# Four graph layers on one core: the order of two steps on VectorE, and where two small TensorE steps stand between the sums

### Which function is being tuned?

```python
x = _layernorm(x + _L0_gnn_ref(x, adj, W_stack))    # two attention layers
x = _layernorm(x + relu(A_norm @ x @ W))             # block 1: A = adj + I, scaled on both sides
x = _layernorm(x + relu((adj/deg) @ x @ Wn.T + bn + x @ Ws.T + bs))          # block 2
x = _layernorm(x + adj @ (relu(adj @ (x @ W1) + b1) @ W2) + b2)              # block 3
```

### Which lines change?

In VectorE's slot `residual` of tile p moves ahead of `rows_lo` of tile pp. In `body` the 28 steps, spread evenly over the 48 chunks before, are now taken after the first and third chunk of every tile, and after all four chunks of tiles 8 and 10. Their number and order stay. Both hold for blocks 1 and 2.

```diff
                         p, pp = before(b, u), before(b, u, 2)
                         if ep:
                             total(*p)
+                        if ep:
+                            residual(*p)
                         if fin:
                             rows_lo(*pp)
                         if ep:
-                            residual(*p)
                             norm(*p)
                         if fin:
                             self_term(*pp)
...
-                    parts, total = NCH * (NT - BANKS), 2 * (NT - 2)
                     for t in range(BANKS, NT):
                         for c in range(NCH):
                             chunk(k, c, t)
-                            if project:
-                                n = NCH * (t - BANKS) + c
-                                steps((n + 1) * total // parts - n * total // parts)
+                            if project and (c % 2 == 0 or t in (BANKS + 4, BANKS + 6)):
+                                steps(1)
```

### Where does the old version spend its time?

The page is one execution under the profiler, slowest core; times in us unless marked ns, Lnnn a source line. Parts: engine busy times, 40 slices in busy tenths (PEclk is TensorE's granted clock), DMA queues, the critical chain, the costliest instruction groups (busy, mean ns, idle before and its releaser), DMA issues.

```text
span 735.0 us, 13241 instructions
## 1 busy us (share of the span) xinstructions
PE 719.0 (98%) x3984; PEld 613.1 (83%) x3984; DVE 481.4 (66%) x1111; ACT 337.3 (46%) x785; POOL 324.6 (44%) x346
## 2 busy tenths in 40 slices
PE   8999999999999999999999999999999999989995
PEld 7888888888888888888888888888777687779985
DVE  3767777777776664655755755754677848875366
ACT  4666565665656455365465465451222412221121
POOL 1157676676766316454454454384664000003200
PEclk9999999999999999999999999999999999999998
DMA  7042424324242201732231232246862222210012
GB/s 271 29 144 93 166 87 144 113 101 156 86 153 76 111 18 58 166 119 74 87 128 71 86 128 72 86 103 126 194 171 87 72 64 66 66 44 2 1 44 74
DMA packets 63139, 72.39 MB, mean 98 GB/s; under 512 B 36336, under 2 KB 56432, under 8 KB 58992
## 3 DMA queue, kind: packets, MB, share of 16 engines
q1 hardware_dynamic: 63088, 71.78, 31.3%
HBM read 46.60 MB, written 16.78 MB: 86 GB/s over the span
## 4 chain that ended last, share of the span: by engine, by line
PE 93%; DVE 3%; issue 1%; ACT 1%; POOL 1%; DMA 0%; SPq 0%; DVEq 0%; POOLq 0%; ACTq 0%
PE scores L1901 39%; PE ob L1901 29%; PE tb L1901 11%; PE tb L2070 7%; PE xb L1901 3%; PE tb L2014 1%; DMA self_term_scratch<-rst 0%; PE tb L1920 0%; PE xb L2095 0%; PE xb L1949 0%; POOL adjr L648 0%; SPq L477 0%; DVE xt_l L1222 0%; PE scores L2371 0%; DVE zb L1611 0%
## 5 line engine op out<-in xcount | busy, mean ns | idle before, releaser
L671 POOL TENSOR_TENSOR prob<-prob,arow 128x512 f32<-128x512 f32 x128 | 191.9, 1521 | 145.9 <-ACT prob L875 145.8
L1901 PE MATMUL ob<-val,stationary 128*128 128x512 f32 x960 | 186.7, 344 | 0.0
L1901 PEld LDWEIGHTS ob<-val,stationary 128*128 128x128 f32 x960 | 146.7, 189 | 18.4
L1222 DVE TENSOR_TENSOR stationary<-tb,stationary 128x512 fp32r<-128x512 f32 x128 | 85.4, 687 | 57.3 <-ACT stationary L776 56.1
L1901 PE MATMUL scores<-wst_h,whs_h 128*128 128x512 f32 x256 | 102.6, 401 | 0.0
L1901 PE MATMUL scores<-wst_h,whs_l 128*128 128x512 f32 x256 | 100.0, 390 | 0.0
L1901 PE MATMUL scores<-wst_l,whs_h 128*128 128x512 f32 x256 | 99.8, 390 | 0.0
L1319 DVE TENSOR_REDUCE row_values<-scores 128x1 f32<-128x512 f32 x128 | 85.9, 683 | 13.5 <-PE scores L1901 12.0
L776 ACT ACTIVATE stationary<-tb 128x512 fp32r<-128x512 f32 x128 | 72.9, 595 | 42.4 <-PE tb L2070 40.9
L875 ACT ACTIVATE prob<-scores,row_values 128x512 f32<-128x512 f32 x128 | 86.8, 690 | 11.4 <-DVE row_values L1326 11.4
L2070 PE MATMUL tb<-ident,prob 128*128 128x128 f32 x512 | 71.7, 272 | 0.0
(11 more groups left out here) (227 smaller groups left out, 1191.7 us busy)
## 6 DMA issues: line engine op xcount, KB each, us to landing
arow<-in_adj SPq DMA_DIRECT2D x32, 1024.0 KB, 5.2
adjacency_halves<-arow SPq DMA_DIRECT2D x16, 512.0 KB, 3.0
features_scratch<-xs SPq DMA_DIRECT2D x32, 128.0 KB, 1.9
xres<-features_scratch SPq DMA_DIRECT2D x32, 128.0 KB, 2.1
keep<-in_x SPq DMA_DIRECT2D x4, 512.0 KB, 7.2
xres<-in_x SPq DMA_DIRECT2D x16, 128.0 KB, 2.0
self_term_scratch<-rst SPq DMA_DIRECT2D x16, 128.0 KB, 1.7
rin<-self_term_scratch SPq DMA_DIRECT2D x16, 128.0 KB, 2.2
```

The source lines that it names most:

```text
L671: nc.gpsimd.tensor_tensor(prob[u][:, cs], prob[u][:, cs], arow[u][:, cs], ALU.mult).then_inc(g.msk.sem, 1)
L1222: return nc.vector.tensor_tensor(dst, v, h.bitcast(F32), ALU.subtract)
L1901: return nc.tensor.matmul(o, l, r, start=start, stop=stop)
```

### How fast was the old version?

| what | value |
|---|---|
| time, median of 3 runs | 736.37 us (735.82 to 736.77) |
| the profiled execution | 736.77 us, span 735.0 us, granted clock 0.997 |
| TensorE busy over the span | 719.0 us (98%) |
| VectorE, ScalarE busy over the span | 481.4 us (66%), 337.3 us (46%) |
| TensorE on the chain that ended last | 93% |
| block 1, one chunk: four matmuls of 512 columns to `ob` at 586.92 us, the next four start at | 587.83 us |
| block 1, `project` of two tiles with three chunks and one `rows` between, starts | 569.14 and 573.53 us |
| block 2, the four matmuls of `project` start, and the next chunk starts | 631.21 and 631.61 us |
| block 2, `total`: mean of its two operations on `tb` (L1611, L1614) | 474 and 484 ns |
| block 2, `moving_lo`: mean of its two operations (L1222, L1746) | 283 and 291 ns |

### What happened to the run time?

New time over old: 1.0169, so slower.

The changed kernel takes 748.15 us (747.47 to 749.39, 4 runs), the kernel before 736.1 us (735.7 to 736.77, 4 runs): a ratio of 1.0169, with a 95% interval of 1.0155 to 1.0181. It is 12 us slower, and it does the same work.

A forecast was written before the change was run, and what follows sets the result against it. TensorE was taken to bound both bodies, VectorE close behind. Loop stalls of 6.6 us (block 1) and 7.9 us (block 2), less 2.5 us given back, made net 12 us slower: 748.5 us, range 743 to 754.

The forecast's parts named there:

- each projection would have to wait for the one before: Blocks 1 and 2: VectorE's dependent steps, now with `residual`, precede the `rows_lo` the next `project` needs; 0.91 slower.
- the 2.5 us that the forecast gave back: Both blocks: one more chunk before the last transposes returns about 0.9 us each, and some small earlier waits go.
- The period of block 1: Block 1, `project` to next `project`: 2.14, 0.42, about 0.96, 1.24 and about 0.42, at least 5.2 us.
- that of block 2: Block 2, between projections: copy ends after 1.05 us, then 0.57, 0.96, 1.24 and 0.42, 4.25 us.
- Block 1's loss: Block 1: the loop stalls TensorE by 4 x 0.8 + 2 x 1.7 = 6.6 us.
- Block 2's loss: Block 2: the loop stalls TensorE by 4 x 0.95 + 2 x 1.85 + 7 x 0.05 = 7.9 us.
- TensorE's own time between projections: Block 2: TensorE's work between projections is about 4.2, 3.3 and 2.4 us for four, three and two chunks.
- the small waits of both blocks: Both blocks: some small waits of the kernel before go, counted within the 2.5 us given back.
- takes waits away at the end of each block: Each block's end: one more chunk before the last transposes gives back about 0.9 us.
- The way to a faster kernel that the prediction named: Both blocks: VectorE far ahead, `rows_lo` filling its root wait, last waits removed: 733.5 us; chance of faster 0.06.

### Why was the prediction right, and where its terms were off?

The forecast was that the kernel gets slower because each projection would have to wait for the one before. The direction, the cause and the total were right (748.5 us forecast, 748.15 measured). That the total is so close is luck: if the 2.5 us that the forecast gave back are halved between the blocks, it had 5.4 us for block 1 and 6.7 for block 2, and they grew by 7.6 and 4.45. Two errors of about 2.2 us cancel.

A projection (`project`) is TensorE's product of a finished tile with the next block's weights, and a gap is the time from the start of one projection to the start of the next. It holds two to four chunks, each of four matmuls of the running sum. The six gaps of two or three chunks in each block of the changed kernel are called crowded.

- The cause. The change makes each projection wait for the one before: TensorE's `project`, ScalarE's copy, VectorE's `self_term` or `moving_lo`, then `total`, the `residual` that was moved ahead, and `rows_lo`, which the next `project` needs. In the changed kernel projections of block 1 start 5.26 to 5.34 us apart whether two or three chunks lie between, and TensorE waits out the difference. With the order of VectorE alone changed the kernel took 747.7 us against 736.32; with the placing alone changed 738.33. With both changed, but VectorE's and ScalarE's steps rearranged (and the store of the self term moved to match) so that `total` and `residual` no longer lie between two projections, it took 741.39 against 737.07, and the crowded projections of block 1 started 3.75 to 4.55 us apart without a listed wait. So the main cause of the 12 us is the order on VectorE, and within it mainly the loop: undoing the loop took back 7.7 us (12.05 us slower than before became 4.3) with `residual` still ahead of `rows_lo`. With only VectorE's steps and the store rearranged it took 754.56 us: ScalarE still made an operand of `total` behind the copy of the projection, which kept the loop closed in block 1, and the later store added waits, so that TensorE's waits there rose from 7.8 to 14.4 us. The mere lateness of `rows_lo` is real but smaller: in the kernel of 741.39 us, which also has `self_term` and `moving_lo` ahead of `rows_lo`, it lengthens six gaps of four chunks by some 3.5 us. How much of the 12 us it makes in the changed kernel was not measured apart.
- The period of block 1, forecast at 5.2 us from durations of the trace before, was 5.3, and that of block 2, forecast at 4.25, was 4.32. Adding up the instructions of a chain over three engines gave both to within 0.15 us.
- Block 1's loss was forecast at 6.6 us of waits, less about 1.2 us given back. Measured, the block grew by 7.6 us. The missed part: the first projection, 1.47 us late, was not in the sum. There `residual` of the next tile waited 1.01 us for its operand from DRAM, and `rows_lo`, now behind it, came later by that and by `residual` itself. The slightly longer period adds 6 x 0.1 us.
- Block 2's loss was forecast at 7.9 us, less about 1.2. Measured, the block grew by 4.45. The mis-sized term is TensorE's own time between projections: taken as 4.2, 3.3 and 2.4 us for four, three and two chunks, it is 4.40 for four (starts at 603.17 and 607.57 us with the placing alone, no wait between), so by chunks of 0.91 about 3.5 and 2.6. In that gap the chunks take 0.93 to 0.98 us each and not the 0.91 that the forecast used. Against 4.32 the six crowded gaps then lose 4 x 0.8 + 2 x 1.7 = 6.6 us and the seven gaps of four nothing. The kernel before had also lost about 1 us there already, where the forecast had only 0.7 us for the small waits of both blocks: its 13 gaps took 51.15 us (603.40 to 654.55), where five of four and eight of three chunks come to about 50.
- That the new placing takes waits away at the end of each block was right. The waits for the last normed tiles, 1.1 and 1.5 us before, are 0.2 us and none after, as their transposes now come one chunk later behind the last projection.
- The way to a faster kernel that the prediction named (733.5 us) needed VectorE to run so far ahead that the loop never closes. It did not: `project` of one tile is part of what the next `project` waits for, and the even starts 5.26 to 5.34 us apart show no lead. The gain named there, `rows_lo` filling VectorE's wait for the square root, is real: with VectorE's steps rearranged and block 2's loop open (the kernel of 754.56 us) VectorE's slot in block 2 takes 3.57 us where it took 3.89 before.

The six crowded gaps of each block explain most of the size. With the even placing nearly the same loss came mainly from gaps of three chunks, of which seven in each block end in a listed wait of 0.54 to 0.95 us, so the placing hardly mattered once the order was changed: 747.7 us and 748.15 us.

### What carries over to other kernels?

When a step on an in-order engine is moved ahead of another, follow the moved step round: what follows the released step on every engine, and what the next round of it waits for. If the moved work now lies between one round and the next, its duration is part of every round (here about 1.2 us of `residual` in rounds of 5.3 and 4.3), even where that engine is busy only 65% of the span. In a trace such a loop shows as starts that are equally far apart although the work between them differs; and an order on a third engine (here ScalarE's copy ahead of an unrelated scaling) can keep it closed after the obvious link is cut.

### What had not been expected of the hardware

VectorE's wait for another engine can be filled with a step that is ready. In the kernel before `norm` stood 0.36 us idle for ScalarE's square root in each slot; with `rows_lo` in that place the root is ready when VectorE comes to it, and block 2's slot in the kernel of 754.56 us is shorter by 0.32 us.

A stop of TensorE costs more than the wait that the profile lists. The matmul behind the first of a stopped projection starts 0.34 us later and not 0.23, and the listed waits grew by 10.2 us where the two blocks grew by 12.05.

A load came late in the kernel of 741.39 us: the operand of `residual` landed 2.85 us after VectorE was free for it. On SyncE's timeline it was issued at 516.79 us, behind a transposing load that had taken the queue for 2.47 us from 513.65, and a store. It also landed about 3.4 us after its issue, where the median of these loads in that kernel is 2.1. Which of the two held it back was not tried.
